# Loading the first key table and the first input tile in float32 on SyncE's queue and casting them on chip

### Which function is being tuned?

```python
def quat_linear(x, W, b):
    xs = x.reshape(B, T, 4, D4)
    A = jnp.einsum('btcd,wdo->btcwo', xs, W) + b
    r = A[:, :, 0, 0] - A[:, :, 1, 1] - A[:, :, 2, 2] - A[:, :, 3, 3]
    ...                                    # i, j, k: other signs
    return jnp.concatenate([r, i, j, k], axis=-1)
q = quat_norm(quat_linear(x, qW, qb))
k = quat_norm(quat_linear(x, kW, kb))
v = quat_linear(x, vW, vb)
scores = jnp.einsum('bthd,bshd->bhts', q_, k_) * scale
scores = scores + jnp.mean(jnp.sin(J[:T])) * 0.1
out = jnp.einsum('bhts,bshd->bthd', jax.nn.softmax(scores, -1), v_)
...                                        # projection, norm, quantized product, second layer
```

### What was edited?

The key table and the first input tile are loaded as float32, by SyncE, behind two small loads and ahead of the bias rows, into memory not yet in use. ScalarE casts the key table and two quarters of the tile to bf16, VectorE negates the key table from the float32 copy and casts the other two quarters. GpSimd's other table loads wait for the second quarter. VectorE's query bias columns stand behind its casts. TensorE waits for each quarter in the first group.

```diff
+        KW32 = TX[:, 512:2560]
+        def X32(c, n=1):
+            return fview(TY2, 8192, 4096)[:, 512 * c:512 * (c + n)]
...
 # SyncE
             y.dma_start(out=SMALL[:, 8:16], in_=KB4).then_inc(*up("kb4", by=16))
+            y.dma_start(out=KW32.rearrange("p (w h c) -> p w h c", h=2, c=256),
+                        in_=KW.rearrange("w (h p) c -> p w h c", p=128)).then_inc(*up("kpos", by=16))
+            for k in range(4):
+                y.dma_start(out=X32(2 * k, 2).rearrange("p (c n) -> p c n", n=512),
+                            in_=XF[256 * k:256 * k + 256, 0:512].rearrange("(c p) n -> p c n", p=128)
+                            ).then_inc(*up("xs%d" % k, by=16))
+            y.dma_start(out=SMALL[:, 16:24], in_=QB4).then_inc(*up("qb4", by=16))
             y.dma_start(out=VBST, in_=VBI.broadcast_to([128, D])).then_inc(*up("vbst", by=16))
-            y.dma_start(out=SMALL[:, 16:24], in_=QB4).then_inc(*up("qb4", by=16))
 # GpSimd
-            table(bview(TE, 24576, 2048), KW, "kpos")
-            x_load(0)
+            g.wait_ge(*at("xs1"))
             table(VPOS, VW, "vpos")
 # ScalarE
+            s.wait_ge(*at("kpos"))
+            s.activation(bview(TE, 24576, 2048), KW32, AF.Copy).then_inc(*up("kcast"))
+            for k in (0, 2):
+                s.wait_ge(*at("xs%d" % k))
+                s.activation(XA(0, 2 * k, 0, 1024), X32(2 * k, 2), AF.Copy).then_inc(*up("xc", k))
 # VectorE
-            v.wait_ge(*at("kpos"))
-            v.tensor_scalar(bview(TE, 28672, 2048), bview(TE, 24576, 2048), -1.0, None, ALU.mult).then_inc(*up("kneg"))
...
             chain(bias_cols(8, 8))
+            v.wait_ge(*at("kpos"))
+            v.tensor_scalar(bview(TE, 28672, 2048), KW32, -1.0, None, ALU.mult).then_inc(*up("kneg"))
+            for k in (1, 3):
+                v.wait_ge(*at("xs%d" % k))
+                v.tensor_copy(XA(0, 2 * k, 0, 1024), X32(2 * k, 2)).then_inc(*up("xd", k))
             v.wait_ge(*at("qb4"))
             bias_cols(0, 16).then_inc(*up("bias"))
 # TensorE
-                if kind == "k" and h == 0:
+                if kind == "k" and h == 0 and i:
                     t.wait_ge(*at("x%d" % (i % 2), i))
                 if u == 0:
+                    t.wait_ge(*at("kcast"))
                     t.wait_ge(*at("kneg"))
...
                     for ic in range(8):
+                        if not u and not j and ic % 2 == 0:
+                            t.wait_ge(*at("xd" if ic % 4 else "xc", ic // 2))
```

### What does the profiler show before the change?

The page is one execution under the profiler, slowest core; times in us unless marked ns, Lnnn a source line. Parts: engine busy times, 40 slices in busy tenths (PEclk is TensorE's granted clock), DMA queues, the critical chain, the costliest instruction groups (busy, mean ns, idle before and its releaser), DMA issues.

```text
span 2053.7 us, 43415 instructions; the slowest of 8 cores (2044.7 to 2053.7 us)
## 1 busy us (share of the span) xinstructions
PE 1815.6 (88%) x14874; PEld 809.2 (39%) x15022; DVE 1067.1 (52%) x1568; ACT 1616.9 (79%) x2212; POOL 406.4 (20%) x271
## 2 busy tenths in 40 slices
PE   4999998888888989989989989899888799999995
PEld 2444444333222323323223322233345465556553
DVE  5655652476232244622254423464384568888873
ACT  2344339999999999999999999999624677887872
POOL 3000000000001000110000100001010267766775
PEclk9999999999999999999999999999999699999998
DMA  7323211100411010020101112202633301111111
GB/s 103 83 41 73 41 31 56 40 27 6 131 42 60 6 44 22 19 78 4 47 4 37 41 38 42 53 17 61 157 60 75 73 23 43 43 51 45 43 43 42
DMA packets 59731, 100.01 MB, mean 49 GB/s; under 512 B 21489, under 2 KB 42097, under 8 KB 58114
## 3 DMA queue, kind: packets, MB, share of 16 engines
q1 hardware_dynamic: 37010, 66.72, 10.0%
q0 software_dynamic: 22512, 30.51, 8.7%
HBM read 88.86 MB, written 22.02 MB: 54 GB/s over the span
## 4 chain that ended last, share of the span: by engine, by line
ACT 43%; PE 31%; issue 16%; DVE 6%; POOL 1%; DMA 1%; ACTq 1%; DVEq 0%; POOLq 0%
ACT TE L756 40%; PE PALL L1155 13%; PE PALL L1295 7%; PE PALL L1262 2%; PE PALL L1332 2%; PE PALL L1342 1%; PE PALL L1211 1%; PE PALL L1313 1%; DMA TE<-XF 1%; DVE SMALL L1102 1%; DVE TY L1089 1%; ACTq L755 1%; POOL TY L679 1%; PE PALL L1377 1%; DVE TY L1035 1%
## 5 line engine op out<-in xcount | busy, mean ns | idle before, releaser
L756 ACT ACTIVATE TE<-PALL,BIASB 128x1024 bf16<-128x1024 f32 x1088 | 1131.9, 1112 | 22.1 <-PE PALL L1168 11.9
L1168 PE MATMUL PALL<-TE,TY 64*128 64x512 bf16 (+1 forms) x2560 | 425.6, 351 | 117.0 <-ACT TE L756 115.7
L1184 PE MATMUL PALL<-TE,TY 128*64 128x512 bf16 (+1 forms) x2560 | 339.1, 357 | 0.7 <-ACT TE L756 0.7
L1193 PE MATMUL PALL<-TE,TY 128*64 128x512 bf16 x2176 | 325.7, 379 | 0.0
L1168 PEld LDWEIGHTS PALL<-TE,TY 64*128 64x128 bf16 x2560 | 123.0, 93 | 513.0 <-issue 511.5
L1028 DVE COPY TY<-PALL 128x512 f32<-128x512 f32 (+1 forms) x40 | 24.5, 612 | 345.3 <-PE PALL L1193 345.3
L771 ACT ACTIVATE TY<-PALL,SMALL 128x384 bf16<-128x384 f32 x272 | 155.9, 584 | 48.1 <-DVE SMALL L1063 47.5
L703 ACT ACTIVATE TX<-PALL,BIASB 128x512 f32<-128x512 f32 (+1 forms) x104 | 66.2, 658 | 148.4 <-PE PALL L1155 147.0
L611 POOL TENSOR_TENSOR TX<-TX 128x1024 f32<-128x1024 f32 x17 | 40.0, 2356 | 657.1 <-DVE TY L954 657.1
L1155 PE MATMUL PALL<-TE 128*128 128x512 bf16 (+1 forms) x692 | 143.9, 368 | 21.5 <-DMA TE<-XF 20.8
L1193 PEld LDWEIGHTS PALL<-TE,TY 128*64 128x64 bf16 x2176 | 120.3, 110 | 107.4 <-issue 7.3
(11 more groups left out here) (136 smaller groups left out, 2277.3 us busy)
## 6 DMA issues: line engine op xcount, KB each, us to landing
TE<-WOD SPq DMA_DIRECT2D x5, 2048.0 KB, 8.1
TX<-XST SPq DMA_DIRECT2D x17, 512.0 KB, 3.4
TY<-Y2SP POOLq DMA_DIRECT2D x17, 512.0 KB, 3.5
YOUT<-TY SPq DMA_DIRECT2D x17, 512.0 KB, 2.6
TE<-FWD SPq DMA_DIRECT2D x4, 2048.0 KB, 9.7
Y2SP<-TY SPq DMA_DIRECT2D x17, 256.0 KB, 2.0
TE<-XF POOLq DMA_DIRECT2D x8, 512.0 KB, 10.2
TY<-XF POOLq DMA_DIRECT2D x8, 512.0 KB, 9.4
```

The costliest lines, as they stand in the source:

```text
L756: s.activation(EXPS(m), PB(2 * (m % 2), 0, 1024), AF.Exp, bias=BIASB[:, 63:64], scale=0.125).then_inc(*up("exp", m))
L1168: op = t.matmul(PB(2 * (m % 2) + hh, x * w, w), KB(c, (s * k + x) * 128, 128, 64 * hh, 64), QB(c, 0, w, 64 * hh, 64), start=True, stop=Tru ...
L1184: t.matmul(PB(6, 0, w)[64 * hh:64 * hh + 64, :], VB((s + d) * k + x, (2 * c + hh) * 64, 64), EXPS(m + d)[:, hh * 512 + x * w:hh * 512 + x ...
L1193: op = t.matmul(PB(7, 0, 512)[64 * hh:64 * hh + 64, :], ONEB, EXPS(m + d)[:, hh * 512:hh * 512 + 512], start=(first and d == 0), stop=(las ...
```

### What were the times without the change?

| What | Before |
|---|---|
| time, median of 3 (us) | 2055.51 |
| lowest, highest (us) | 2052.45, 2056.11 |
| span of the profiled execution, slowest core (us) | 2053.7 |
| spans of the eight cores (us) | 2044.7 to 2053.7 |
| busy: PE, ACT, DVE, POOL | 88%, 79%, 52%, 20% |
| first key matmul (us from the span's start) | 27.00 |

### Did it help?

New time over old: 1.0027, so close to no change.

The change made the kernel slower: 2060.84 us median against 2056.11 us of the kernel before beside it, a ratio of 1.0027 with a 95% interval of 1.0018 to 1.0037, which is 5.6 us (0.0027 x 2056). Medians are taken over all executions, a few of which the chip ran in a slower state; the ratios leave those out, and where the two differ the ratio is the one to read.

What follows compares the result with a forecast made beforehand. VectorE's run up to the first PSUM-freeing write was taken to become the limit on TensorE's third unit, which would start 1 to 3.5 us earlier, most likely 2, moving the rest one for one: 2053.5 us, 2048.5 to 2057 in 8 of 10.

Steps and rivals of the forecast that it cites:

- the load: First 45 us: 3.1 MB of float32 takes 13 to 15 us, lands near 18, cast by 19; first unit some 8 us earlier.
- the earlier start turns into waiting for VectorE: Before the third unit: it starts 1 to 3.5 us earlier, most likely 2; the other 6 us become waiting for "cv".
- the rest of VectorE's run: Query bias columns to first sum 17.6 us, 5.0 more to first write, now behind the last cast; write at 39 to 41.7.
- overlap with GpSimd's sums: VectorE's run after the last cast: spared this overlap and some loads, by estimate up to 2.5 us.
- the third unit's start move the rest one for one: TensorE, first 45 us: what moves its third unit moves stage A's end and the rest about one for one.
- the gain forecast from that one core: Whole kernel: third unit most likely 2 us earlier, giving 2053.5 us, 2048.5 to 2057 in 8 of 10 cases.
- The way to slower that was named: GpSimd's delayed loads compete, last quarters land at 22, sums overlap VectorE throughout; third unit 3.5 us later, 2059 us; slower 0.08.

### Why was the prediction wrong?

**What was nearly right: the load.** The forecast had 3.1 MB of float32 arriving by about 18 us and cast by 19. On the slowest core the last quarter came at 19.3 us and was cast by 20.5, and over the eight cores the first key matmul moved from 23.0 to 14.0 us.

**What was right: that the earlier start turns into waiting for VectorE.** The forecast said that TensorE would finish its first unit early and then wait for the scalar "cv". It did, for 3.1 us on that core. "cv" was forecast at 30 to 32.7 us; it came at 30.8 there and at 29.2 on average.

**The step that failed: the rest of VectorE's run was carried over at its old length, less a saving.** The forecast took the 17.6 us from the query bias columns to the first sum as fixed, and said that the change would save up to 2.5 us of overlap with GpSimd's sums. The saving came, and was larger: from the query bias columns to "cv" VectorE took 9.8 us on average instead of 13.6. But the stretch behind "cv", which the forecast carried over at its 3.95 us, took 8.45, so the run as a whole became 0.7 us longer. GpSimd's sums of a bias row were not removed but moved by 8.5 us (two-input sums from 18.1 to 26.6 us on average), because their row now lands behind 3 MB of float32 on the same queue and GpSimd's own loads are held until the second quarter is in. Before, they lay over small float32 work of VectorE (twelve additions 5.88 us with part of them, 4.50 without) and were over when the copies began. Now they lie over the last of those additions and over the sixteen bf16 copies of the value table, which take 0.81 instead of 0.28 us each while a two-input sum runs. The copies took 7.75 us instead of 3.32, the first write came at 42.8 us on average (40.0 before, 39 to 41.7 forecast), and stage B started 4.4 us later.

**The main cause of the slowdown is this overlap of GpSimd's sums with VectorE's copies, and it is shown from both sides.** With GpSimd's sums held behind the copies and all else of the change kept, the copies took 3.32 us again, stage B started at 306.2 us instead of 312.8, and the kernel was faster than the one before (ratio 0.9986, 0.9975 to 0.9997). With the old loads and the sums put on the copies, these took 7.75 us and the kernel was slower than before by a ratio of 1.0017 (1.0007 to 1.0027). So what slows the copies is neither the float32 loads nor their traffic. The change is at fault through the place to which it moves the sums.

The Trainium skill, page "SBUF — State Buffer", section "SBUF: two separate sides", says that VectorE and GpSimd share a pair of ports that one instruction holds for its whole length while the other blocks, and that a VectorE operation in a two-port mode, or one with two SBUF inputs against a GpSimd operation that reads SBUF, needs it. For VectorE the trace agrees: 0.81 us for a copy beside sums of 0.78 us, and 0.29 us without them. For GpSimd no run here shows a block: twelve sums took 9.16 us beside the copies (kernel after, core 5) and 9.11 before, beside other work. That the port is what is shared is the page's statement; the runs show the overlap and its price.

**A second term was missing: the clock.** The forecast had the second unit end about when the first write comes, and let the third unit's start move the rest one for one. TensorE instead idled 3.0 to 9.1 us before its third unit, and on seven of the eight cores the granted clock was then at 0.5, the lower level, for some microseconds. From the third unit's start to stage B the kernel after needed 269.1 us on average (312.8 - 43.7), against 267.5 before. The one core that kept the full clock needed 267.3, as did those that kept it in the kernel before. With TensorE held back at the start, so that it idled less before the third unit, it was 267.4 (311.2 - 43.8): starting TensorE 12.6 us later made stage B start 1.6 us earlier. So of the 4.4 us, 2.8 are VectorE's later write and 1.6 the restart.

**The baseline was read from one core.** On the core whose page was read, the tile landed at 27.0 us and TensorE had no further wait, so its third unit began near 43. VectorE's first write there, at 42.1 us, is among the latest of the eight; the mean is 40.0, and seven of the eight cores already waited 0.2 to 2.5 us for VectorE before their third unit. As long as VectorE's run kept its start and length, an earlier tile had nothing to give them. The start did not keep either: that core began its query bias columns at 19.45 us, the eight on average at 17.4, and began it once the key table had landed. Behind the last cast of the tile it began at 19.4, 2.1 us later. The 2.8 us of the later write are this 2.1, less 3.8 saved before "cv", plus 4.5 lost behind it. The range set around the gain forecast from that one core, 2048.5 to 2057 us, missed the 2060.84 us.

**The way to slower that was named** had the sums overlap VectorE to the end, with 2059 us, but given a small chance and tied to quarters landing at 22 us. They landed at 19.3 and the sums overlapped all the same, as they start with a bias row that lands behind the quarters (GpSimd's wait for it ended at 22.6 us on that core).

**What stays open.** The ratio is 5.6 us and the start of stage B accounts for 4.4; the remaining 1.2, of which the profiles show 0.7 behind that point, are within the ratio's interval (3.7 to 7.6 us) and were not looked for. A kernel with both the sums and TensorE held was not tried. With the sums alone held the clock still fell on six cores, and from the third unit to stage B it took 268.9 us.

### What carries over to other kernels?

When a load is moved ahead on a queue, list what now lands later behind it, which engine starts on that, and what the other engines will be doing at that moment: a small job off the path (here twelve sums on one partition) can cost more by where it falls than the load saves. Look most closely at GpSimd work beside VectorE's short bf16 copies. Before pricing an earlier start, look on every core at the next wait behind it; if it ends on the same engine for most cores, an earlier start is only a longer idle time, and on TensorE an idle time can cost the clock as well (here 1.6 us). A job that is moved off one stretch of another engine's work must be followed to the stretch on which it lands.

### What did the runs show of the hardware?

- A VectorE copy of 128 x 512 bf16 took 0.28 to 0.29 us alone and 0.81 us beside GpSimd's two-input sums of 0.76 to 0.81 us each, though these work on a single partition of 256 elements. Beside GpSimd's one-input operations of the same size, 1.0 us each, it took 0.47 to 0.48 us (old loads with the sums put on the copies, core 4).
- Float32 additions of 256 columns on VectorE, twelve in a row with waits between them, took 4.50 us without GpSimd's sums, 5.88 with part of them (kernel before, core 6), and 7.01 and 8.39 with them alongside throughout (kernel after, cores 1 and 0).
- DMA traffic did not slow the copies: they took 3.32 us with a DMA share of 1.15 beside them (31 to 35 us, kernel before, core 6), and 3.32 again with all the float32 loads in the kernel and the sums held.
- In one execution of the kernel before, the first matmul behind the input tile's load started at 19.4 us on one core and at 27.0 on another.
- Twelve of GpSimd's sums took 9.11 us beside VectorE's float32 work (kernel before, core 6) and 9.16 beside the copies (kernel after, core 5): the overlap that nearly tripled the copies did not lengthen them. No run shows these sums with VectorE idle.
